# Self-attention by chunks inside the cross-attention loop and the leaf loop, and a reordered entry of the second cross attention

### Which function is being tuned?

```python
x = x + ffn0(layernorm(x))                          # experts, end of layer 0
# second cross attention: 16 heads of 8, 128 context rows of 96, with a mask
x = x + xattn1(layernorm(x), ctx, mask, Wq, Wk, Wv, Wo)
# self-attention inside each sequence of 64 rows, one head of 128
q, k, v = split(layernorm(x) @ W)                   # W: 128 x 384
s = triu(q @ k.T / sqrt(128)); s = where(s == 0, MASK_NEG, s)
x = x + softmax(s) @ v
# fast feed-forward: three trees (q, k, v) of 15 nodes and 16 leaves of 128 -> 64 -> 128
z = layernorm(x)
for n in "qkv":                                     # hard routing, four levels
    leaf = descend(z @ node_w[n] + node_b[n])
    h = relu(z @ w1[n] + b1[n]) * one_hot(leaf)     # all 16 leaves are computed, then masked
    out[n] = h @ w2[n] + one_hot(leaf) @ b2[n]
x = x + softmax(out.q @ out.k.T / sqrt(128)) @ out.v
```

### What was edited?

The self-attention and the layer norms around it are worked by chunks. Chunk 0 is placed in the iterations 4 to 15 of the cross attention's loop, one small step in each; chunk 1's norm and its projections stand at that loop's end. The rest of chunk 1, and chunks 2 and 3, are placed in the leaf loop, whose twelve steps are divided into four slots each (the number s below). Node scores and leaf selection go by chunks too, and so do the write and the spreading of the one-hot rows. The two barriers around the self-attention are gone. The probabilities, scores and projections of one chunk have small buffers of their own, used by one chunk after another.

```diff
+        norms = [(4, 0), (4, 1), (5, 0), (5, 1), (4, 2), (5, 2), (4, 3), (5, 3)]
+        later = [{}, {0: "exp", 1: "weights", 4: "outputs", 5: "norm5", 6: "rows5", 7: "nodes", 8: "paths"}]
+        for s0 in (8, 19):
+            later.append({s0 + n: step for n, step in enumerate(
+                ("moments", "norm4", "rows4", "project", "scores", "exp", "weights", "outputs", "norm5", "rows5", "nodes",
+                 "paths"))})
+        fillers = {6: "rows", 7: "queries", 8: "keys", 9: "scores", 10: "values", 13: "weights", 14: "outputs"}
```

On TensorE, the steps, and the two loops that hold them:

```diff
+            def own_project(c, w, b):
+                pe.wait_ge(ld["wqkv"], 16)
+                pe.wait_ge(S_("ln_ev"), rows_done(4, c))
+                pe.matmul(ps(b), wqkv[:, D * w:D * w + D], xnT[:, CW * c:CW * c + CW], start=True,
+                          stop=True).then_inc(S_("sa_q"), 1)
+            def own_values(c, b):
+                pe.wait_ge(S_("ln_ev"), rows_done(4, c))
+                for t in range(CT):
+                    mm = pe.matmul(ps(b)[:, P * t:P * t + P], xnT[:, CW * c + P * t:CW * c + P * t + P],
+                                   wqkv[:, 2 * D:3 * D], start=True, stop=True)
+                mm.then_inc(S_("sa_v"), 1)
+            # rows_turned (4 transposes), own_products (8 x 64-row scores), own_weights (4 transposes),
+            # own_outputs (4 products), nodes, paths: in the same form, for one chunk
...
             # xattn1, entry
-                queries(0)
-                queries(1)
-                pe.wait_ge(S_("x1_qev"), 2)
-                project_values(0)
                 pe.wait_ge(S_("x1_mask"), 1)
                 scores(0, 0)
+                norm_transposes(3, range(1, 2))
                 scores(0, 1)
-                norm_transposes(3, range(2, 3))
+                project_values(0)
+                pe.wait_ge(S_("ln_ev"), 3 * CH + 4)
+                keep_busy(6, 14)
                 scores(1, 0)
+                keep_busy(6, 6)
                 for t in range(T + 1):
...
+                    if t == T:
+                        own_project(1, 0, 0)
+                        own_project(1, 1, 1)
                     values(t - 1)
+                    if t == 0:
+                        pe.wait_ge(S_("x_add"), 2 * CH)
+                        keep_busy(5, 8)
...
                     project(t - 1)
-                    if t == 2:
+                    if t == 0:
+                        norm_transposes(3, range(2, 3))
+                    elif t == 3:
                         norm_transposes(3, range(3, 4))
+                    first_chunk(t)
...
             # experts, last chunk: the queries of tiles 0 and 1 of the cross attention
+                    if c == CH - 1 and t == 1:
+                        for n in range(2):
+                            pe.wait_ge(S_("ln_ev"), 3 * CH + 3)
+                            wait(pe, S_("x1_qev"), n)
+                            pe.matmul(ps(7)[:, P:2 * P], wq1[:], xnT[:, P * n:P * n + P], start=True,
+                                      stop=True).then_inc(S_("x1_q"), 1)
...
             xattn1()
-            keep_busy(5, 4)
-            end_phase(pe, 2)
-
-            keep_busy(5, 8)
+            own_values(1, 2)
+            own_products(1, 3)
...
-            norm_transposes(4)
-            # projections, scores, values and attend(0) of all chunks, end_phase(pe, 2),
-            # keep_busy(5, 10), norm_transposes(5), node scores of all chunks
+            rows_turned(5, 0, 6)
+            pe.wait_ge(S_("x1_add"), T)
+            nodes(0, 7)
...
-            for c in range(CH):
-                hidden(0, (2 * c, 2 * c + 1))
-                paths(c)
-            for g2 in range(3 * CH + 1):
-                if 0 < g2 < 3 * CH:
-                    hidden(g2)
-                if g2 == 1:
-                    pe.wait_ge(S_("tr_sel"), CH)
-                    keep_busy(6, 24)
+            hidden(0, range(2))
+            paths(0, 6)
+            pe.wait_ge(S_("sa_vev"), 2)
+            pe.wait_ge(S_("at_own"), 2)
+            hidden(0, range(2, 4))
+            later_chunks(0)
+            hidden(0, range(4, NB))
+            later_chunks(1)
+            for g2 in range(1, 3 * CH + 1):
+                if g2 < 3 * CH:
+                    hidden(g2, range(4))
+                    later_chunks(4 * g2)
+                    hidden(g2, range(4, NB))
+                    later_chunks(4 * g2 + 1)
...
-                if g2:
-                    leaves_out(g2 - 1)
+                leaves_out(g2 - 1, 4 * g2 + 2)        # its slot is called half way through
+                later_chunks(4 * g2 + 3)
```

VectorE, ScalarE and the queue (SyncE) have the counterparts in the same slots. On VectorE, ahead of the leaf loop and in it:

```diff
             xattn1()
-            end_phase(dve, 3)
+            own_masked(1, 3)
+            decide(0, 7)
+            own_lowered()
+            own_maximum(1)
+            own_less(1)
+            select(0, 6)
...
             for g2 in range(3 * CH + 1):
+                later_chunks(4 * g2)
                 if g2 < 3 * CH:
                     dve.wait_ge(selx_in[g2 % 2], 32 * (g2 // 2 + 1))
                     for half in range(2):
+                        if half == 1:
+                            later_chunks(4 * g2 + 1)
...
```

On the queue:

```diff
             rows_out(0)
-            rows_out(1)
-
-            sp.wait_ge(leaf_out[0], 16)
-            spread(0)
-            spread(1)
-            rows_out(2)
-            rows_out(3)
...
+            sp.wait_ge(S_("x1_km"), 2 * T)
+            for g2 in range(3 * CH):
+                c = g2 // 3
+                if g2 % 3 == 0:
+                    if c:
+                        rows_out(c)
+                    sp.wait_ge(leaf_out[c % 2], 16 * (c // 2 + 1))
+                if g2 >= 2:
+                    sp.wait_ge(S_("lf_m"), 2 * (g2 - 1))
                 spread(g2)
```

More of the change, by code:

```diff
@@ L547, in _ @@
             masked_keys(1)
[L548 to L556, removed]
+            g.wait_ge(S_("me_y"), CH)
+            g.memset(pd0, 0.0).then_inc(S_("pd_zero"), 1)
             g.memset(keep, 1.0).then_inc(S_("g3"), 1)
@@ L562, in _ @@
                                 pattern=[[1, S]], channel_multiplier=-1).then_inc(S_("keep"), 1)
-            end_phase(g, 1)
-            layernorm(5)
+            g.wait_ge(S_("keep"), 2)
+            for t in range(T):
+                normalise1(t, 0)
+                normalise1(t, 1)
+                if t + 2 < T:
+                    masked_keys(t + 2)
             g.wait_ge(S_("lf_o"), 3 * CH - 1)
@@ L754, in xattn0, with rows_turned @@
                     late(t)
+            def rows_turned(k, c, b):
+                n = norms.index((k, c))
+                for m in range(CT):
+                    pe.wait_ge(S_("ln_xn"), tiles_before(4, 0) + CT * n + m + 1)
+                    tr = pe.transpose(ps(b)[:, P * m:P * m + P], xn[:, n % 2, m, :], ident[:])
+                tr.then_inc(S_("ln_tr"), 1)
+            def own_project(c, w, b):
[3 more added lines that the diff above has]
+                          stop=True).then_inc(S_("sa_q"), 1)
@@ new lines, in own_products @@
+            def own_products(c, b):
+                pe.wait_ge(S_("sa_qk"), 2 * c + 2)
+                for n in range(2 * CT):
+                    t, u = divmod(n, 2)
+                    mm = pe.matmul(ps(b)[64 * u:64 * u + 64, S * t:S * t + S], q0[:, S * n:S * n + S],
+                                   k0[:, S * n:S * n + S], start=True, stop=True)
+                mm.then_inc(S_("at_sc"), 1)
+            def own_values(c, b):
[4 more added lines that the diff above has]
+                mm.then_inc(S_("sa_v"), 1)
@@ new lines, in own_weights, with own_outputs @@
+            def own_weights(c, b):
+                pe.wait_ge(S_("at_p"), 2 * c + 2)
+                for t in range(CT):
+                    mm = pe.transpose(ps(b)[:, P * t:P * t + P], pd0[:, t, :], ident[:])
+                mm.then_inc(S_("at_pt"), 1)
+            def own_outputs(c, b):
+                pe.wait_ge(S_("at_ptev"), c + 1)
+                pe.wait_ge(S_("sa_vev"), c + 1)
+                for t in range(CT):
+                    mm = pe.matmul(ps(b)[:, P * t:P * t + P], pdT0[:, t, :], v0[:, t, :], start=True, stop=True)
+                mm.then_inc(S_("at_y"), 1)
@@ new lines, in nodes, with paths @@
+            def nodes(c, b):
+                pe.wait_ge(ld["tree"], 16 * 23)
+                pe.wait_ge(S_("ln_ev"), rows_done(5, c))
+                pe.matmul(ps(b)[0:96, :], nw[:], xnT[:, CW * c:CW * c + CW], start=True, stop=True).then_inc(S_("tr_sc"), 1)
+            def paths(c, b):
+                pe.wait_ge(S_("tr_path"), 2)
+                pe.wait_ge(S_("tr_dec"), c + 1)
+                pe.matmul(ps(b)[0:96, :], pathb[:], decb[c % 2][:], start=True, stop=True).then_inc(S_("tr_z"), 1)
@@ new lines, in first_chunk @@
+            def first_chunk(t):
+                step = fillers.get(t)
+                if step == "rows":
+                    rows_turned(4, 0, 5)
+                elif step == "queries":
+                    own_project(0, 0, 5)
```

(202 more changed lines are left out.)

187 lines of the change are left out of this document (99 added, 88 removed).

### What does the profiler show before the change?

One profiled execution on the slowest core, in us unless ns is written; L12 is line 12 of the kernel. 1 busy time (PEld: TensorE's weight loads), 2 busy tenths in 40 slices (PEclk: granted clock), 3 DMA queues, 4 the chain that ended last, 5 costly groups with the idle time before them and its releaser, 6 DMA issues.

```text
span 814.5 us, 17395 instructions
## 1 busy us (share of the span) xinstructions
PE 742.9 (91%) x6646; PEld 462.2 (57%) x6651; DVE 527.8 (65%) x1009; ACT 423.1 (52%) x1454; POOL 315.1 (39%) x240
## 2 busy tenths in 40 slices
PE   8889999999887788988996899997889899999997
PEld 6678787878663233334373566664554354454646
DVE  5766957877748999997566877776462532423425
ACT  2545547464654867781203799994425223424321
POOL 1356513222223979894721588885010000000000
PEclk9999999999998989999896899999889999999999
DMA  7302530330000000000000000000005535434201
GB/s 194 89 19 56 128 101 8 99 104 14 2 2 26 1 0 1 1 0 27 0 1 1 1 3 3 3 2 12 1 1 94 127 68 68 77 65 91 52 0 52
DMA packets 24460, 32.49 MB, mean 40 GB/s; under 512 B 3514, under 2 KB 18650, under 8 KB 24218
## 3 DMA queue, kind: packets, MB, share of 16 engines
q1 hardware_dynamic: 24378, 31.39, 16.9%
HBM read 29.94 MB, written 1.44 MB: 39 GB/s over the span
## 4 chain that ended last, share of the span: by engine, by line
PE 35%; DVE 10%; POOL 7%; ACT 5%; issue 4%; DMA 1%; PEldq 0%; DVEq 0%; SPq 0%; ACTq 0%; POOLq 0%; PEld 0%
PE bank L1071 9%; PE bank L1088 7%; POOL pool L483 5%; PE bank L1096 4%; DVE pool L1451 3%; POOL pool L475 2%; PE bank L976 2%; ACT pool L1777 2%; ACT bank L1811 2%; DMA pool<-leaf_rows 1%; PE bank L958 1%; PE bank L1032 1%; DVE xn L1178 1%; PE bank L587 1%; PE bank L797 1%
## 5 line engine op out<-in xcount | busy, mean ns | idle before, releaser
L1918 ACT ACTIVATE pool<-bank,b 128x512 f32<-128x512 f32 x96 | 66.0, 688 | 112.4 <-PE bank L1071 112.4
L465 POOL TENSOR_TENSOR pool<-pool,rs 128x1024 f32<-128x1024 f32 x32 | 60.7, 1897 | 139.0 <-DVE rs L1271 139.0
L1777 ACT ACTIVATE pool<-bank,nmx 128x128 f32<-128x128 f32 x256 | 90.1, 415 | 10.3 <-DVE nmx L1366 9.3
L1720 ACT ACTIVATE pool<-bank,nmx 128x128 f32<-128x128 f32 x256 | 90.0, 422 | 0.1
L516 POOL TENSOR_TENSOR pool<-pool 128x512 f32<-128x512 f32 x64 | 81.5, 1305 | 16.9 <-ACT pool L1821 16.8
L1071 PE MATMUL bank<-xnT,w 128*128 128x512 f32 x192 | 84.9, 592 | 0.0
L483 POOL TENSOR_TENSOR pool<-pool,rs 128x1024 f32<-128x1024 f32 x32 | 60.6, 1896 | 54.3 <-DVE rs L1392 53.9
L1451 DVE TENSOR_TENSOR_SCAN pool<-bank,pool 128x512 f32<-128x512 f32 x64 | 76.3, 1210 | 2.3 <-issue 1.6
L567 POOL MEMSET pool<- 128x2048 f32 x1 | 1.8, 1805 | 186.8 <-PE bank L1088 186.8
L1720 ACT ACTIVATION_READ_ACCUMULATOR pool<-bank,nmx 128x1 f32 x256 | 67.2, 262 | 0.0
L921 PE MATMUL bank<-pool,ident 128*128 128x512 f32 x128 | 67.0, 609 | 0.0
(11 more groups left out here) (206 smaller groups left out, 1456.9 us busy)
## 6 DMA issues: line engine op xcount, KB each, us to landing
pool<-in_ctxT SPq DMA_DIRECT2D x32, 192.0 KB, 4.2
pool<-leaf_rows SPq DMA_DIRECT2D x12, 512.0 KB, 9.8
bselb<-leaf_rows SPq DMA_DIRECT2D x12, 512.0 KB, 10.5
cx<-in_ctx SPq DMA_DIRECT2D x8, 192.0 KB, 2.8
ctxT<-in_ctxT SPq DMA_DIRECT2D x1, 1536.0 KB, 9.5
x_sb<-in_x SPq DMA_DIRECT2D x4, 256.0 KB, 10.1
w<-in_q_w SPq DMA_DIRECT2D x2, 512.0 KB, 4.0
w<-in_k_w SPq DMA_DIRECT2D x2, 512.0 KB, 4.3
```

Of the source, the lines that this page charges most:

```text
L465: g.tensor_tensor(own, own, rs[:, t % 2, 8 * half:8 * half + 8, None].broadcast_to([P, 8, KEYS]), ALU.mult).then_inc(S_("xa_norm"), 1)
L1720: ex = act.activation(prob[t % 2][:, h, :], ps(g)[:, P * j:P * j + P], ACT.Exp, bias=nmx[:, h:h + 1], accum_out=sm[:, t % 2, h:h + 1])
L1777: ex = act.activation(prob1[t % 2][:, h, :], ps(g)[:, P * m:P * m + P], ACT.Exp, bias=nmx1[:, h:h + 1], accum_out=sm1[:, t % 2, h:h + 1])
L1918: act.activation(hT[g2 % 2][:, k, :], ps(n % 4), ACT.Relu, bias=b1[:, w, k:k + 1]).then_inc(S_("lf_h"), 1)
```

### What were the times without the change?

| | before |
|---|---|
| median of 3 runs | 814.6 us (812.49 to 818.86) |
| profiled execution, its own time | 816.22 us |
| span in its profile | 814.5 us |
| TensorE busy | 742.9 us (91%) |
| VectorE busy | 527.8 us (65%) |
| ScalarE busy | 423.1 us (52%) |
| GpSimd busy | 315.1 us (39%) |
| granted TensorE clock, mean | 0.96 |

### What was expected?

The prediction took the kernel as stages behind barriers, with 50 us of short dependent pieces, a full cross attention and a TensorE-only leaf loop; -52 + 6 + 16 + 3 - 6 = -33 gave 782 us, range 768 to 796.

### Faster or slower?

Run time went up by 1.4%.

The changed kernel takes 823.7 us (median of 8 runs, 821.5 to 832.0) against 813.6 us before (8 runs). The ratio is 1.0142, 95% interval 1.0107 to 1.0177: slower by 1.4%, where 782 us were forecast.

A forecast was written before the change was run, and what follows sets the result against it.

The forecast's parts named there:

- The barriers' stretch: From last cross-attention row to first leaf output: 73 us today, about 21 us afterwards for chunk 0's chain, so 52 us less.
- Chunks 1 to 3 in the leaf loop: Leaf loop: chunks 2 and 3 and the rest of chunk 1 add 16 us, in-order waits between engines 3 us.
- The strongest way to a slower kernel: Leaf loop: about 27 small steps in TensorE's order each wait 2 us for VectorE or ScalarE, losing 54 us, near 833.
- Chunk 0 in the full cross attention: Cross attention's loop, TensorE and ScalarE full: chunk 0 goes in with chunk 1's projections, adding 6 us.
- The reordered entry: Acts on 16 us at clock 0.58 with TensorE busy 9.14: first scores some 6 us earlier, so -6.

### Why was the prediction wrong?

The forecast was 782 us, faster by 33 us; the kernel became slower by 10.1 us (823.7 against 813.6 us, ratio 1.0142, 1.0107 to 1.0177). The main cause is that the steps of chunk 0, and chunk 1's norm and projections, cost 41.9 us inside the cross attention's loop, where 6 us of TensorE time were counted. With the same steps worked one after the other behind the loop, the loop is as long as before (160.0 against 159.3 us) and the kernel takes 812.2 us. The four terms of the sum against what the profiles show: -51.0 us for -52, +15.8 for +19, +41.9 for +6, and +0.7 for -6; with 3.5 us of one execution ahead of these stages they make the 10.9 us between the two spans.

**The barriers' stretch, -52 us: right.** The two barriers with the whole self-attention between them were to shrink to a chain of one chunk. From the last addition of the cross attention to the first leaf output 74.1 us became 23.1, so -51.0. The chain of node scores, decision, selection, transfer and mask had been priced at 21 us.

**Chunks 1 to 3 in the leaf loop, +16 us for the work and +3 for waits: about right.** The loop's stretch grew by 15.8 us, 3 less than the two terms together, and TensorE is busy 51.00 of 51 us from 676 to 727, so hardly a wait is left to count. The strongest way to a slower kernel was named as in-order waits of TensorE. The kind was right and the place was wrong: it was put in the leaf loop, where GpSimd does nothing and TensorE has long work of its own in every slot, and not in the cross attention, where four engines hand a tile round every 6.8 us.

**Chunk 0 in the full cross attention, +6 us: the step that failed.** The busy time of the added work was taken for its price. A loop that is full because four engines pass short pieces to each other has an order, and the inserted work held it up in two ways:

- PSUM bank 5 holds the value products of each tile. The inserted product was written to the same bank, and VectorE emptied it behind the copies of the turned probabilities, so TensorE's value products waited 1.6 us in each plain step, and with them the outputs, the reciprocals and GpSimd. The tiles came every 9.1 us in place of 6.8. With VectorE's step on that bank moved to the head of its iteration they came every 7.4 us, and the changed kernel took 811.6 us.
- The small additions and multiplications of the norms and the softmax wait for the running GpSimd instruction, which in this loop is nearly always running. They stood between one tile's last step and the next tile's maxima. In the kernel before, four such additions of four columns in ten iterations made it slower by 4.7% (3.78 us for the four), and four reductions with one operand by 0.4% (0.71 us). In the changed kernel, with the small additions and multiplications of these steps replaced by reductions of the same number and shape (that part of norms and softmax is then left out), it took 809.5 us.

Both together took 801.2 us, and their gains in the loop add up (12.3 and 13.1, together 25.3 us); 22.9 us of this lie between tiles 5 and 15, where the changed kernel had lost 32.7. What remains there against the kernel before is 17.3 us: 8.5 us were gained up to tile 3; 8.4 us were lost between tiles 3 and 5, where the row normalisations wait instead, TensorE idles, and the clock falls to 0.57 for the 12 us behind; 9.8 us between tiles 5 and 15, with added work in each; and 7.6 us behind the last tile's normalisation (15.9 against 8.3 us). In the changed kernel this last part is 17.2 us, and TensorE waits 4.22 us there for VectorE, which is at chunk 1's norm and chunk 0's addition. No run separates the causes within these parts.

**The reordered entry, -6 us: the gain came and was given back, and the term was worth nothing.** The first scores came 5.1 us earlier (31.1 against 36.3 us from the first expert product), near the 6 us of the forecast, and the first normalisation of the fourth tile 8.5 us earlier (61.4 against 69.9 us). But the Newton step and the row normalisation of the cross attention's last chunk were moved from the loop's start, where the tiles came only every 9.8 and 10.9 us, to an iteration at full pace, and the tiles 3 to 5 took 23.2 us in place of 13.8: 9.4 us back. With the steps of chunk 0 and chunk 1 worked behind the loop the same two distances are there with nothing else inserted, and the loop is 0.7 us longer than before. The forecast looked at the stretch from 431 to 447 us with its clock of 0.58. The next stretch of the kernel before, 447 to 466 us at clock 0.81, holds this norm's wait for GpSimd, as these rows of its trace show (the first is the same instruction where GpSimd does nothing; the third ends with the second):

```profile
440.98 0.17 DVE L1169 TENSOR_SCALAR lnv<-lnv 128x4 f32<-128x4 f32 x1
...
456.45 1.91 POOL L483 TENSOR_TENSOR pool<-pool,rs 128x1024 f32<-128x1024 f32 x1 [0.90 <-DVE rs L1392]
...
456.63 1.75 DVE L1169 TENSOR_SCALAR lnv<-lnv 128x4 f32<-128x4 f32 x1
```

They were there to be seen before the change, and they would have priced the norms in the loop.

### What carries over to other kernels?

Work put into a loop that several engines share costs by the place it takes in each engine's order, not by its busy time: ask for every inserted piece what is waiting behind it, which buffer it blocks, and who empties that buffer and when. Where GpSimd runs most of the time, VectorE's small instructions from SBUF to SBUF can be dear: additions of two operands took 0.95 us each here, against 0.18 for a reduction, and a multiplication with one tensor operand up to 1.75 in place of 0.17. So norms and softmax pieces belong where GpSimd is idle, as in the leaf loop of this kernel. And a chain moved out of a stage is not free where it lands: here 30 us in the open, at half clock, were cheaper than 42 us inside the full loop.

### What was not expected of the hardware?

- The wait for GpSimd moves rather than ends: once reductions stood in place of the additions ahead of them, four row normalisations from SBUF to SBUF took 3.16 us in place of 1.11.
- Idle time of TensorE of 3.5 us in a stretch of 10 was followed by about 12 us at a granted clock of 0.57, the lower of its two levels (1.2 GHz) for most of it, although TensorE was busy throughout; behind such a stall in the changed kernel eight score products took 1.92 us in place of 1.03. With the moved steps worked one after the other behind the loop, 31 us with TensorE busy 18.20 had a mean clock of 0.56.
